# A graph layer with residual and norm on one core: x A computed early, spill levels apart, part of the row evictions on DVE

**Profile.** How to read it: one execution, slowest core, us unless ns; L and a number is a source line. 1 busy time by engine, 2 the same in 40 slices (tenths; PEclk the granted TensorE clock), 3 DMA queues, 4 the chain that set the end, 5 groups by cost and what they waited for, 6 DMA issues and landing times.

```text
span 1846.8 us, 43940 instructions
## 1 busy us (share of the span) xinstructions
PE 1542.8 (84%) x17476; PEld 919.7 (50%) x17476; DVE 1191.7 (65%) x3078; ACT 881.2 (48%) x1229; POOL 171.9 (9%) x211
## 2 busy tenths in 40 slices
PE   3566565677746899999999999999999999999997
PEld 3556565677642444444444444444444444444444
DVE  8999999999973445554555555545555455555544
ACT  1111110000004566666666666666666666666664
POOL 1000000000001111111110011111111110011110
PEclk8555555665657899999999999999999999999998
DMA  6111121410008443334333333344433332333320
GB/s 97 54 67 59 57 68 37 108 50 4 1 4 202 126 85 72 84 72 83 81 73 73 83 84 66 79 85 82 73 81 74 84 81 66 79 84 70 76 37 9
DMA packets 134069, 131.72 MB, mean 71 GB/s; under 512 B 27969, under 2 KB 125930, under 8 KB 133794
## 3 DMA queue, kind: packets, MB, share of 16 engines
q1 hardware_dynamic: 124104, 110.65, 21.0%
q0 software_dynamic: 8480, 17.51, 9.8%
q10 hardware_dynamic: 1290, 0.78, 0.2%
HBM read 112.10 MB, written 16.81 MB: 70 GB/s over the span
## 4 chain that ended last, share of the span: by engine, by line
PE 59%; DVE 28%; ACT 6%; issue 5%; DMA 1%; DVEq 0%; ACTq 0%; SPq 0%
PE slot L1099 33%; PE acc L1113 19%; ACT big L480 5%; DVE big L698 5%; DVE big L679 5%; DVE big L703 3%; DVE big L709 3%; DVE big L735 2%; DVE big L729 2%; DVE big L736 2%; PE slot L1143 2%; PE acc L1123 2%; DVE big L705 1%; PE slot L1144 1%; PE slot L1145 1%
## 5 line engine op out<-in xcount | busy, mean ns | idle before, releaser
L480 ACT ACTIVATE big<-slot 128x768 bf16<-128x768 f32 x1000 | 770.2, 812 | 449.4 <-PE slot L1099 449.0
L1099 PE MATMUL slot<-big 128*128 128x384 bf16 x3800 | 727.6, 328 | 57.9 <-ACT big L480 38.4
L1099 PEld LDWEIGHTS slot<-big 128*128 128x128 bf16 x3800 | 322.6, 98 | 431.6 <-issue 176.8
L837 DVE TENSOR_SCALAR big<-big,iota_k 128x512 bf16<-128x512 f16 x950 | 296.1, 351 | 325.3 <-PE slot L1099 317.9
L1113 PE MATMUL acc<-big 32*128 32x385 bf16 x8000 | 415.7, 325 | 0.0
L1036 PE MATMUL acc<-big 125*100 125x64 f16 x1600 | 145.0, 273 | 150.8 <-DVE big L736 150.8
L1113 PEld LDWEIGHTS acc<-big 32*128 32x128 bf16 x8000 | 165.6, 93 | 208.6 <-issue 101.3
L565 POOL DMA_INDIRECT big<-x,sp_i x175 | 165.7, 947 | 1054.2 <-PE acc L1123 1004.1
L847 DVE TENSOR_TENSOR big<-col_lo,iota_lo 128x512 bf16<-128x512 f16 x500 | 209.8, 420 | 80.7 <-PE acc L1113 80.5
L1036 PEld LDWEIGHTS acc<-big 125*100 125x100 f16 x1600 | 139.6, 200 | 156.9 <-DVE big L736 156.9
L1025 PE MATMUL acc<-big,tri 125*125 125x100 f16 x1600 | 175.4, 301 | 34.2 <-DVE big L679 34.2
(11 more groups left out here) (140 smaller groups left out, 874.1 us busy)
## 6 DMA issues: line engine op xcount, KB each, us to landing
big<-rows SPq DMA_DIRECT2D x100, 640.0 KB
x<-big SPq DMA_DIRECT2D x19, 480.0 KB, 2.9
big<-x SPq DMA_DIRECT2D x32, 192.0 KB, 2.5
big<-in_x SPq DMA_DIRECT2D x24, 256.0 KB, 2.7
out<-big SPq DMA_DIRECT2D x24, 256.0 KB, 6.0
big<-in_x SPq DMA_DIRECT2D x19, 320.0 KB, 3.5
big<-x SPq DMA_DIRECT2D x20, 288.0 KB, 3.4
big<-x,sp_i POOLq DMA_INDIRECT x175
```

The costliest lines, as they stand in the source:

```text
L480: act.activation(xg[n % NX][:, :, 0:F3], slot[z % 2][:, :, 0:F3], ACT.Copy).then_inc(s["xg_ready"], 1)
L837: last = nc.vector.tensor_scalar(W[G_ % NW_][:, k, :].rearrange("p (c h n) -> p c h n", c=4, h=4), brow[i % NB].rearrange("p (h c n) -> p ...
L1099: ins = nc.tensor.matmul(slot[z % 2][:, j, 0:F3], W[G_ % NW_][:, k, (c % 4) * P:(c % 4 + 1) * P], xwin[:, win_at(c) + k, :], start=k == 0, ...
```

**Timings so far.**

| | before |
|---|---|
| time, median of 3 | 1848.8 us (1848.11 to 2784.01) |
| profiled execution: time / span | 1848.64 us / 1846.8 us |
| busy over the span: PE, DVE, ACT, POOL | 84%, 65%, 48%, 9% |
| 0 to 480 us: PE, DVE, ACT busy; granted PE clock | 289.94, 462.19, 56.58 us; 0.58 |
| 860 to 1260 us: PE, DVE, ACT busy; granted PE clock | 383.61, 212.87, 261.41 us; 1.00 |
| chain that ended last | PE 59%, DVE 28%, ACT 6%, issue 5% |

**Reference program.**

```python
h_self = x @ W_lin + b_lin
messages = x[dst] @ W_msg + b_msg
msg_sum = segment_sum(messages, src, 12500)
counts = segment_sum(ones, src, 12500)
h_agg = msg_sum / maximum(counts, 1)[:, None]
h = relu(concatenate([h_self, h_agg], 1) @ W_upd + b_upd)
out = layernorm(x + h)
```

**Change tried.** x A plus the constant row is computed in the first stage for each of 20 blocks of x (transposes, an eviction, products, an eviction, a store) and kept in DRAM as `base`; the second stage loads it beside x. `turn` and `update` then work on the mean alone, and `mean` adds the message constant to the loaded rows. The seven spill levels are loaded, waited for and added one by one, at groups 4, 6, ... 16 of a block instead of together at 15. In the first 14 pairs of a block the odd pairs are copied out of PSUM by DVE, the others by ACT. Two parts of a spill decode go through SBUF, and the order of the splits and casts around `route` changes.

```diff
-        FIN1, FIN2, SPILL_AT = 8, 14, 30
+        FIN1, FIN2 = 8, 14
+        def spill_at(v):
+            return 4 + 2 * v
...
+        def by_dve(n):
+            return n_win(2 * (n % STEPS)) == 1 and n % 2 == 1
...
+            def take_xT(b):            # ACT
+                act.wait_ge(s["x_turned"], b + 1)
...
+                act.activation(xT_blk, slot[0][:, :, :].rearrange("p a e -> p (a e)")[:, 0:XJ * P], ACT.Copy).then_inc(s["xT_taken"], 1)
+            def take_base(b):
+                act.wait_ge(s["base_made"], b + 1)
...
+                act.activation(base_blk[b % 2][0:n, :], slot[1][0:n, :, :].rearrange("p a e -> p (a e)")[:, 0:XJ * F], ACT.Copy).then_inc(s["base_taken"], 1)
...
                 if u < XB:
+                    take_xT(u)
+                if 0 < u < XB:
+                    cast_hi(u)
+                if u < XB:
                     cast_mid(u)
-                    if u + 1 < XB:
-                        cast_hi(u + 1)
                 take_T(u)
+                if u < XB:
+                    take_base(u)
...
             def split_1(b):
                 dve.wait_ge(s["hi_cast"], b + 1)
+                dve.wait_ge(s["x_turned"], b + 1)
...
+                if 0 < u <= XB:
+                    split_2(u - 1)
+                route(u)
                 if u < XB:
                     split_1(u)
-                route(u)
-                if u < XB:
-                    split_2(u)
...
+                def take_rows(n):      # DVE
+                    dve.wait_ge(s["gathered"], n + 1)
+                    if n >= NX:
+                        dve.wait_ge(s["aggregated"], n - NX + 1)
+                    z = turn_of[("pair", n)]
+                    nc.vector.tensor_copy(xg[n % NX][:, :, 0:F3], slot[z % 2][:, :, 0:F3]).then_inc(s["xg_made"], 1)
...
                     nc.vector.tensor_tensor(S, S, bc(cnt[:, 1, :], F), ALU.mult).then_inc(s["S_ready"], 1)
+                    dve.wait_ge(base4_loaded[q % 2], 16 * (q // 2 + (2 if q == Q - 1 else 1)))
+                    for h in range(4):
+                        ins = nc.vector.scalar_tensor_tensor(out=base4[q % 2][:, h, :], in0=bmsg_rep, scalar=cnt[:, 2, h:h + 1], in1=base4[q % 2][:, h, :],
+                                                             op0=ALU.mult, op1=ALU.add)
+                    ins.then_inc(s["constant_added"], 1)
...
-                    for h in range(4):
-                        ins = nc.vector.scalar_tensor_tensor(out=Y[:, h, :], in0=bmsg_rep, scalar=cnt[:, 2, h:h + 1], in1=slot[z % 2][:, 0, h * F:(h + 1) * F],
-                                                             op0=ALU.mult, op1=ALU.add)
-                    ins.then_inc(s["h_read"], 1)
+                    nc.vector.tensor_tensor(Y, base4[q % 2], slot[z % 2][:, 0, :].rearrange("p (h f) -> p h f", f=F), ALU.add).then_inc(s["h_read"], 1)
...
                                 hot_windows(n // 20, n % 20)
+                            if by_dve(q * STEPS + 2 * g + 1):
+                                take_rows(q * STEPS + 2 * g + 1)
+                            if n < 20 * Q:
                                 hot_nodes(n // 20, n % 20)
...
+            def turn_x(b):             # PE
+                pe.wait_ge(x_loaded[b % 2], 16 * (b // 2 + 1))
...
+                for j in range(XJ):
+                    ins = nc.tensor.transpose(slot[0][:, j // 4, j % 4 * P:j % 4 * P + n], x_blk[b % 2][0:n, j * F:(j + 1) * F], ident[0:n, 0:n])
+                ins.then_inc(s["x_turned"], 1)
+            def make_base(b):
+                pe.wait_ge(s["xT_taken"], b + 1)
...
+                for j in range(XJ):
+                    o = slot[1][0:n, j // 4, j % 4 * F:(j % 4 + 1) * F]
+                    nc.tensor.matmul(o, xT_blk[:, j * P:j * P + n], A, start=True, stop=False)
+                    ins = nc.tensor.matmul(o, ones[:, 0:n], const_pad[:, :], start=False, stop=True)
+                ins.then_inc(s["base_made"], 1)
...
                 if u + 1 < U:
                     count_before(u + 1)
+                if u < XB:
+                    if u == US + 2:
+                        pe.wait_ge(s["lo_taken"], 1)
+                    turn_x(u)
                 fill_bins(u)
+                if u < XB:
+                    make_base(u)
...
-                    for v in range(LEV):
-                        for h in range(4):
-                            rows = slice(h * SL, (h + 1) * SL)
-                            ins = nc.tensor.matmul(acc[h][:, 0:F3 + 1], L_sp[rows, v // 2, :, v % 2], xg_sp[rows, v, 0:F3 + 1], start=False, stop=False)
+                    for h in range(4):
+                        rows = slice(h * SL, (h + 1) * SL)
+                        ins = nc.tensor.matmul(acc[h][:, 0:F3 + 1], L_sp[rows, v // 2, :, v % 2], xg_sp[rows, v, 0:F3 + 1], start=False, stop=False)
...
-                    for h in range(4):
-                        ins = nc.tensor.transpose(slot[z % 2][:, 1, h * P:(h + 1) * P], x4[q % 2][:, h, :], ident[:, :])
...
-                        nc.tensor.matmul(o, SX[:, 0, h, :], B, start=True, stop=False)
-                        nc.tensor.matmul(o, SX[:, 1, h, :], A, start=False, stop=False)
-                        ins = nc.tensor.matmul(o, ones[:, :], const_pad[:, :], start=False, stop=True)
+                        ins = nc.tensor.matmul(o, SX[:, h, :], B, start=True, stop=True)
```

More of the change, by code:

```diff
@@ L59, in gnn_program @@
     x3_dram = nc.dram_tensor("x3", [N + PAD, F3], bf16, kind="Internal").ap()
+    base_dram = nc.dram_tensor("base", [N, F], f32, kind="Internal").ap()
     rows_dram = nc.dram_tensor("rows", [H, C, SL], f16, kind="Internal").ap()
@@ L76, in gnn_program @@
         WIN_BYTES = NWIN * F3 * 2
-        AREA_BYTES = 77 * 1024
+        AREA_BYTES = 79 * 1024
         big = sb("big", [P, (WIN_BYTES + AREA_BYTES) // 4], f32)
@@ L108, in gnn_program @@
         x3_blk = [shaped(pre.take(XJ * F3, bf16), "p (j f) -> p j f", f=F3) for _ in range(2)]
+        xT_blk = pre.take(XJ * P, f32)
+        base_blk = [pre.take(XJ * F, f32) for _ in range(2)]
         low_diag = shaped(pre.take(2 * C, f32), "p (k c) -> p k c", k=2)
@@ L138, in gnn_program @@
         d_a, d_b, d_c, d_e = [shaped(one_b.take(CS * SL, i32), "p (c n) -> p c n", n=SL) for _ in range(4)]
+        los_s, dsp_s = [shaped(one_b.take(Q * CS, f16), "p (q c) -> p q c", c=CS) for _ in range(2)]
         d_d = shaped(one_b.take(Q * CS, f32), "p (q c) -> p q c", c=CS)
@@ L152, in gnn_program @@
         x4 = [shaped(two.take(4 * F, f32), "p (h f) -> p h f", h=4) for _ in range(2)]
-        SX = shaped(two.take(8 * F, f32), "p (v h f) -> p v h f", v=2, h=4)
+        base4 = [shaped(two.take(4 * F, f32), "p (h f) -> p h f", h=4) for _ in range(2)]
+        SX = shaped(two.take(4 * F, f32), "p (h f) -> p h f", h=4)
         Y = shaped(two.take(4 * F, f32), "p (h f) -> p h f", h=4)
@@ L218, in gnn_program @@
                  "flag_ready flag_summed flag_known rows_ready wT_made wT_taken w_made w_taken dve_made edges_ready "
-                 "hi_cast r1_made mid_cast lo_made OH_ready R_made R_taken Q_made route_ready T_made T_taken decoded lo_ready lo_laid lo_taken dm_ready sv_made spills_ready "
-                 "rows_stored wins_loaded tail_wins_loaded W_ready L_ready Lsp_ready gathered xg_ready ones_set "
+                 "x_turned xT_taken base_made base_taken constant_added hi_cast r1_made mid_cast lo_made OH_ready R_made R_taken Q_made route_ready T_made T_taken decoded lo_ready lo_laid lo_taken dm_ready sv_made spills_ready "
+                 "rows_stored wins_loaded tail_wins_loaded W_ready xg_made L_ready Lsp_ready gathered xg_ready ones_set "
                  "aggregated spilled sums_taken S_ready S_turned SX_taken h_made h_read y_ready var_ready std_ready normed "
@@ L226, in gnn_program @@
         x_loaded = [sem(f"s_x_loaded{i}") for i in range(2)]
+        base_stored = [sem(f"s_base_stored{i}") for i in range(2)]
+        base4_loaded = [sem(f"s_base4_loaded{i}") for i in range(2)]
         x3_stored = [sem(f"s_x3_stored{i}") for i in range(2)]
@@ L229, in gnn_program @@
         x4_loaded = [sem(f"s_x4_loaded{i}") for i in range(2)]
-        spill_loaded = sem("s_spill_loaded")
+        spill_loaded = [sem(f"s_spill_loaded{v}") for v in range(LEV)]
         stored = [sem(f"s_stored{i}") for i in range(2)]
         STEPS = U
-        FIN1, FIN2, SPILL_AT = 8, 14, 30
+        FIN1, FIN2 = 8, 14
+        def spill_at(v):
+            return 4 + 2 * v
         NPIECE = Q * NS
@@ L254, in gnn_program @@
         turn_of = {k: z for z, k in enumerate(turns)}
+        def by_dve(n):
+            return n_win(2 * (n % STEPS)) == 1 and n % 2 == 1
+        dve_takes = [sum(by_dve(m) for m in range(n)) for n in range(Q * STEPS + 1)]
         block = ctx.enter_context(nc.Block())
@@ L282, in store_x3, with store_base @@
                              x3_blk[b % 2][0:n, :, :]).then_inc(x3_stored[b % 2], 16)
+            def store_base(b):
+                sp.wait_ge(s["base_taken"], b + 1)
```

(119 more changed lines are left out.)

**Outcome.** Change in run time: +1.5%.

The changed kernel takes 1874.84 us (median of 7; 1872.80 to 1876.89) against 1848.11 us: a ratio of 1.0146, 95% interval 1.0134 to 1.0158. It is slower by 26.7 us. One execution of the kernel before took 2784.01 us; the seven others lie between 1847.13 and 1848.80 us, and the ratio goes by those. The profiled execution's span grew from 1846.8 to 1873.2 us.

What follows compares the result with a forecast made beforehand. Steady part bound by ACT where chunks have one window, by TensorE with two or three. Net gain 1.6 us times 25 blocks, 40 us, against 8 us lost in the first stage: likeliest 1817 us, between 1785 and 1852 us.

Steps and rivals of the forecast that it cites:

- The products taken out of `update`: In a two-window stage, eight of twelve fp32 products of the update go; a block of four tiles gains about 1.8 us.
- DVE's pace in a group: In one-window groups, DVE with copy and one-hots needs about 1.6 us, the same as ACT's 1.69 us.
- The loss at the mean: DVE also holds sums and mean and gains four constant additions, so gathers wait: 0.4 us of loss on each block.
- The prediction's way to the other side: Waits cost DVE 2 us in each of twenty blocks, the mean holds TensorE 2 us in each of 25: 1890 us.
- The first stage: Twenty blocks of x A add TensorE work, some 5 us, and two ACT evictions ahead of casts: 8 us in all.

**Why the prediction was wrong.**

1817 us was forecast, with a range of 1785 to 1852 us; 1874.8 us was measured.

- **The products taken out of `update`: right.** They were to bring 1.8 us in each of 25 blocks; the part of a block behind the one-window pairs went from 35.88 to 33.90 us, 1.98 us, with the new places of the spills in it.
- **DVE's pace in a group: right.** DVE was to need about 1.6 us for a group with a copy, the same as ACT. With DVE copying only the last four of its seven pairs in a block the changed kernel took 1815.6 us, with ACT copying all pairs 1813.9 us: no difference. The copy took 0.955 us, 0.9 us was forecast. The Trainium skill, "VectorE: DVE Perf Modes", section "Why PSUM operands drop a tier", says that an operand in PSUM keeps DVE from its fastest modes, and at the plain rate for fp32. The trace fits that, with 1.24 ns a column in the copy (0.955 us for 768 columns) against 0.82 ns in a one-hot from SBUF (0.42 us for 512), but the one-hot also reads a narrower type, and no run here separates the two.
- **The loss at the mean: the step that failed, by its size.** "I put 0.4 us of loss on each block" was a term for just this mechanism, DVE holding sums, mean, additions and copies at the start of a block while gathers wait; it was not worked out. It measured 2.32 us in a block whose clock is whole and 3.59 us in one whose clock falls, 3.0 us on the mean. (The rest of the change leaves this part of a block as it was: with all copies on ACT it took 14.81 us, 0.55 us of it TensorE's wait behind the constant additions, against 14.31 us.) In the kernel before, the fourth group's gather had 0.44 us to spare for its window one-hot. Two row copies and four constant additions ahead of that one-hot in DVE's list brought it 2.34 us later and the gather 1.90 us later. Two further costs were not in the sum: the next copy, which stands right behind the late one-hot and holds the next gather 0.46 us more, and the clock. The prediction's way to the other side had a mean that holds TensorE up by 2 us in each block, and that is what happened; its other half, 2 us in each of twenty blocks of the first stage, did not.
- **The clock, not foreseen.** After waits of 1.05, 0.37, 1.84 and 0.46 us within 6.6 us TensorE was granted 0.59 of its clock over the next 4 us, and so, or nearly so (0.57 to 0.63), in 12 of the 24 blocks: 1.28 us each, some 15 us over the kernel. With the four constant additions moved to a later group the longest wait was 1.05 us and the clock 1.00. The Trainium skill, "TensorE: Matmul & The Clock Gate", section "HAM oscillation — how this bites in real kernels", describes a loop whose TensorE waits some 3 to 5 us for DMA between its groups of matmuls and is throttled in each turn. This trace shows the throttling in every second turn, with no wait over 1.84 us.
- **The first stage: right in size, in part by luck.** 8 us were forecast, spread over twenty blocks of x A whose evictions stand ahead of casts that DVE needs. The first block of the second stage came 7.3 us later, but from two waits: DVE waited 5.9 us once for a cast behind ACT's copies of the first slab (the routing tables of 20 chunks), and 2.0 us more ahead of the last spill decode.

The main cause of the slowdown is the copying of rows by DVE in the first three groups of a block. With those three copies given back to ACT, and nothing else, the changed kernel takes 1815.6 us, 59 us less; with all seven given back it takes 1813.85 us, 34 us faster than before. The copies alone, put into the kernel before, made it 44 us slower (1892.11 us). The constant additions in the mean make it worse: moved to a later group they give back 39.7 us with the copies in place, some 15 us of that through the clock. The two gains can't be added, for they come to 100.7 us, and by the two blocks read the starts of 24 blocks lost only some 71 us.

Three things stay open. No run had both the copies on ACT and the additions moved. What decides in which block the clock falls is not shown. And a PSUM slot of its own for the slab, which might give back some of the first stage's 5.9 us, was not tried.

**What to carry to other kernels.**

Before work is moved to an engine with a lower busy share, look at that engine's list in the stretch where the work lands: what else stands in it there, and what another engine needs from behind it. In the kernel before, an average of 53% busy hid a stretch of 6.8 us at the start of each block in which DVE was busy 6.27 us with sums, mean and one-hots (1025.69 to 1032.50 us), and TensorE's next gather had 0.44 us to spare. Where such a list has a burst, give the moved work to the groups away from it, and put what is not needed yet (here the constant additions) behind what is.

**What the runs showed of the hardware.**

The granted clock fell to its lower level in 12 of 24 blocks, nearly by turns, with no single wait of TensorE over 1.84 us in them. In one of them, from 1093.00 to 1097.70 us TensorE was busy 2.40 of 4.70 us, and the four microseconds from 1098.70 us had 0.59; the block before had the same waits and the full clock. In the first stage the opposite was seen: with x A added TensorE was busy 325.75 of the first 480 us, it was 289.94, and the granted clock rose from 0.58 to 0.70.
